# The last attention's projections as three products of split tokens and weights

## The diff under test

The weights of the last attention are cut into six pieces (k, v, four of q; 128 x 2 x 512 each). ScalarE writes each piece's high part in units 10 to 15 of the first routed layer. GpSimd subtracts and writes the low parts over the fp32 weights: three pieces ahead of its next norms, two after them, one between two rope additions. VectorE splits the turned tokens of each batch into high and low in place of one copy. A projection becomes three products per half of the features, six fp32r matmuls in place of two fp32 ones. The loads of the third and fourth weight blocks of the second routed layer wait until the seventh projection is done, since the high parts share their space.

```diff
+PIECES5 = [("k", 0), ("q", 0), ("v", 0), ("q", 1), ("q", 2), ("q", 3)]
+PIECE_HIGHS = {10: 0, 11: 1, 12: 2, 13: 3, 14: 4, 15: 5}
...
             for c in range(NCH):
+                if c == 2:
+                    sp.wait_ge(p5_done, PROJ5.index(("k", 1)) + 1)
                 sp.dma_start(*load_chunk(c, 0)).then_inc(in_dn[c], 16)
...
+            def piece_low(p):
+                pool.wait_ge(w0H_ready, E0 + 2 + p)
+                nc.gpsimd.tensor_tensor(piece5(p, wq5L, wkv5L), piece5(p, wq5, wkv5), high5(p).bitcast(F32),
+                                        ALU.subtract).then_inc(w0L_ready, 1)
+            for p in range(3):
+                piece_low(p)
             norm(8, 20, 1)
             norm(9, 22, 1)
             norm(10, 24, 1)
+            piece_low(3)
+            piece_low(4)
             rope_add(0)
+            piece_low(5)
             rope_add(1)
             norm(11, 21, 1)
...
+            def piece_high(p):
+                if p == 0:
+                    act.wait_ge(in_kv5, 16)
+                    act.wait_ge(in_w5, 16)
+                    act.wait_ge(w0L_ready, E0 + 1)
+                nc.scalar.activation(high5(p), piece5(p, wq5, wkv5), ACT.Copy).then_inc(w0H_ready, 1)
...
+                if u in PIECE_HIGHS:
+                    piece_high(PIECE_HIGHS[u])
...
+            def split_turned(n, b):
+                cols_ = slice(b * P, (b + 1) * P)
+                turned = ps[2][:, 0:KD * P].rearrange("p (k t) -> p k t", k=KD)
+                dve.wait_ge(xT_done, n)
+                then(nc.vector.tensor_copy(x5H[:, :, cols_], turned))
+                nc.vector.tensor_tensor(x5L[:, :, cols_], turned, x5H[:, :, cols_].bitcast(F32),
+                                        ALU.subtract).then_inc(xT_ready, 1)
...
-                    copy_batch(8, 0)
+                    split_turned(8, 0)
...
-            copy_batch(9, 1)
+            split_turned(9, 1)
...
-                over_tokens(ps[m % 2][:], i // NKV if kind == "q" else i, weights).then_inc(p5_done, 1)
+                p = PIECES5.index((kind, i % NKV if kind == "q" else 0))
+                pe.wait_ge(w0L_ready, E0 + 2 + p)
+                b = i // NKV if kind == "q" else i
+                high, low, tokens = high5(p), piece5(p, wq5L, wkv5L), slice(b * P, (b + 1) * P)
+                product3(ps[m % 2][:], [(x5H[:, k, tokens], x5L[:, k, tokens], high[:, k], low[:, k]) for k in range(KD)],
+                         True, True).then_inc(p5_done, 1)
```

More of the change, by code:

```diff
@@ L183, in perceiver @@
         wkv5 = at("wkv5", [P, KD, 2 * NKV * P], AT_QL)
+        wq5L = at("wq5L", [P, KD, NH * P], AT_CTX, F32R)
+        wkv5L = at("wkv5L", [P, KD, 2 * NKV * P], AT_QL, F32R)
+        wq5H = at("wq5H", [P, KD, NH * P], AT_V + 10 * KB, F32R)
+        x5L = at("x5L", [P, KD, B * P], AT_V + 26 * KB, F32R)
+        wv5H = at("wv5H", [P, KD, NKV * P], AT_V + 28 * KB, F32R)
+        wk5H = at("wk5H", [P, KD, NKV * P], AT_S1 + 28 * KB, F32R)
         hx = at("hx", [P, B, D], AT_MASK)
@@ L267, in perceiver @@
         xn = sb("xn", B, D)
+        x5H = at("x5H", [P, KD, B * P], small[0], F32R)
         xnT = sb("xnT", KD, B * P)
@@ L318, in query_bank, with piece5, high5 @@
             return PR[1] if u and u % 2 == 0 else PO
+        def piece5(p, q_weights, kv_weights):
+            kind, c = PIECES5[p]
+            return q_weights[:, :, c * GW:(c + 1) * GW] if kind == "q" else kv_weights[:, :, GW * (kind == "v"):][:, :, 0:GW]
+        def high5(p):
+            kind, c = PIECES5[p]
+            return wq5H[:, :, c * GW:(c + 1) * GW] if kind == "q" else (wv5H if kind == "v" else wk5H)[:]
         LG = (ps[4], ps[0])
@@ L2120, in _ @@
                     pe.wait_ge(xT_ready, 8)
-                    pe.wait_ge(in_kv5, 16)
                     project5(0)
                 if u == NU0 - 1:
-                    pe.wait_ge(in_w5, 16)
                     project5(1)
```

## What the kernel has to compute

```python
x = x + cross_attention(norm(x), ctx)      # 16 query heads, 2048 keys
x = x + linear_attention_swiglu(norm(x))
x = x + routed(norm(x))                    # shared expert + 8 experts, 256 wide ("first routed layer")
x = x + linear_branch(norm(x), ctx)
x = x + attention(norm(x))                 # 16 q heads, 4 k and 4 v heads of 128, rope ("last attention")
x = x + routed32(norm(x))                  # 32 experts, top 6, and a shared one

def attention(x):
    q, k, v = x @ q_kernel, x @ k_kernel, x @ v_kernel   # 256 -> 2048, 512, 512
    q, k = rope(q), rope(k)
    ...
```

## Where the time went without the edit

| | before |
|---|---|
| runs | 634.45, 635.18, 635.3 us |
| profiled execution's own time | 635.36 us |
| its span in the trace | 633.6 us |
| TensorE busy | 613.3 us (97%) |
| VectorE busy | 465.9 us (74%) |
| GpSimd busy | 391.2 us (62%) |
| ScalarE busy | 327.2 us (52%) |
| chain that ended last | TensorE 72%, VectorE 11%, GpSimd 8%, ScalarE 4% |

### One profiled run, no edit

The page is one execution under the profiler, slowest core; times in us unless marked ns, Lnnn a source line. Parts: engine busy times, 40 slices in busy tenths (PEclk is TensorE's granted clock), DMA queues, the critical chain, the costliest instruction groups (busy, mean ns, idle before and its releaser), DMA issues.

```text
span 633.6 us, 9334 instructions
## 1 busy us (share of the span) xinstructions
PE 613.3 (97%) x3112; PEld 462.9 (73%) x3112; DVE 465.9 (74%) x878; ACT 327.2 (52%) x753; POOL 391.2 (62%) x276
## 2 busy tenths in 40 slices
PE   8998998999999999999999999999999999999997
PEld 6666556768667586676866468878756679999997
DVE  5699887989889888899888955665796775433333
ACT  3665834908539075380660533465345754565652
POOL 2867798788768767687675810554142424877772
PEclk9999998999999999999999999999999999999999
DMA  8800000000000006000330007040092101545400
GB/s 304 326 1 1 0 2 1 2 0 28 7 1 2 1 2 266 0 1 1 134 149 2 2 0 315 17 184 1 1 388 94 46 25 58 195 155 180 164 3 17
DMA packets 12521, 48.62 MB, mean 77 GB/s; under 512 B 1856, under 2 KB 2240, under 8 KB 11200
## 3 DMA queue, kind: packets, MB, share of 16 engines
q1 hardware_dynamic: 12192, 47.58, 20.2%
q10 hardware_dynamic: 288, 0.53, 0.3%
HBM read 47.84 MB, written 0.26 MB: 76 GB/s over the span
## 4 chain that ended last, share of the span: by engine, by line
PE 72%; DVE 11%; POOL 8%; ACT 4%; issue 4%; DMA 0%; DVEq 0%; POOLq 0%; ACTq 0%
PE ps L1785 11%; PE ps L2062 7%; PE ps L2064 7%; PE ps L2063 7%; POOL psums L511 6%; PE ps L1774 3%; PE ps L1773 3%; PE ps L1772 3%; PE ps L2255 2%; PE ps L1689 2%; PE ps L2055 2%; PE ps L1963 2%; PE ps L1755 2%; PE ps L1730 2%; PE ps L1729 2%
## 5 line engine op out<-in xcount | busy, mean ns | idle before, releaser
L511 POOL TENSOR_TENSOR psums<-psums,S 128x512 f32<-128x512 f32 x108 | 142.8, 1322 | 14.6 <-POOL psums L511 0.4
L1785 PE MATMUL ps<-S,V 128*128 128x512 f32 x256 | 129.0, 592 | 0.3 <-ACT S L714 0.3
L1084 DVE SCALAR_TENSOR_TENSOR S<-ps,krstd,maskT 128x512 f32<-128x512 f32 x128 | 95.5, 747 | 25.3 <-PE ps L1774 22.0
L1772 PE MATMUL ps<-QH,KH 128*128 128x512 f32 x128 | 91.9, 718 | 1.0 <-DVE S L1084 1.0
L1110 DVE TENSOR_TENSOR S<-S,ps 128x512 f32<-128x512 f32 x128 | 79.1, 678 | 8.9 <-PE ps L1798 8.9
L714 ACT ACTIVATE S<-S 128x512 f32<-128x512 f32 x128 | 73.1, 635 | 7.0 <-DVE S L1110 7.0
L602 POOL TENSOR_TENSOR guL<-gu,guH 128x1408 fp32r<-128x1408 f32 x16 | 51.5, 3216 | 39.6 <-ACT guH L886 39.6
L1074 DVE TENSOR_TENSOR ps<-ps,S 128x512 f32<-128x512 f32 x104 | 71.6, 688 | 0.0
L1591 DVE SCALAR_TENSOR_TENSOR h<-ps,comb,sg 128x176 f32<-128x176 f32 x64 | 22.7, 396 | 60.1 <-ACT sg L902 60.0
L495 POOL TENSOR_TENSOR KL<-K,KH 128x512 fp32r<-128x512 f32 x32 | 42.1, 1317 | 28.9 <-ACT K L651 21.4
L1785 PEld LDWEIGHTS ps<-S,V 128*128 128x128 f32 x256 | 46.4, 189 | 14.6 <-issue 5.0
(11 more groups left out here) (277 smaller groups left out, 1625.2 us busy)
## 6 DMA issues: line engine op xcount, KB each, us to landing
gu<-in_gu SPq DMA_DIRECT2D x16, 704.0 KB, 4.6
dn<-in_down SPq DMA_DIRECT2D x12, 384.0 KB, 3.1
ctxF<-in_ctxT SPq DMA_DIRECT2D x8, 512.0 KB, 11.5
wo<-in_wo SPq DMA_DIRECT2D x2, 2048.0 KB, 9.7
w<-in_w SPq DMA_DIRECT2D x1, 2560.0 KB, 8.5
d<-in_d SPq DMA_DIRECT2D x1, 2304.0 KB, 15.0
wq<-in_wq SPq DMA_DIRECT2D x4, 512.0 KB, 12.3
wsw<-in_wsw SPq DMA_DIRECT2D x1, 2048.0 KB, 7.2
```

What stands on the lines that cost most here:

```text
L511: nc.gpsimd.tensor_tensor(psums[n % 2][:], S[:, 0, :] if j == 1 else psums[n % 2][:], S[:, j, :], ALU.add).then_inc(psum_step, 1)
L1084: nc.vector.scalar_tensor_tensor(out=S[:, j, :].rearrange("p (h q) -> p h q", h=GH), in0=SC[j % 3][:].rearrange("p (h q) -> p h q", h=GH), ...
L1772: mm(SC[j % 3][:], KH[:, keys], QH[:], start=True, stop=False)
L1785: last = mm(PO[:], V[n // 2 % 2][:, j, n % 2, :], S[:, j, :], start=(j == 0), stop=(j == NT - 1))
```

## Measured

The edit cost 1.0% of the run time.

The changed kernel takes 641.51 us (median of four runs, 640.51 to 641.81) beside 634.82 us for the kernel before, run beside it: a ratio of 1.0101, 95% interval 1.0089 to 1.0113. That is 6.7 us slower. The span of the profiled execution goes from 633.6 to 639.9 us.

A forecast was written before the change was run, and what follows sets the result against it. A VectorE chain leaning on GpSimd's in-order roots bounds the stage's end, TensorE only the stretch after about 476 us. 3.4 + 1.3 + 0.4 - 0.66 - 2.0 = 2.4 us, perhaps half a microsecond more: 638.0 us, between 635.9 and 640.3.

The forecast's parts named there:

- the first mechanism: End of the first routed layer: GpSimd works in order, so a root VectorE needs stands behind three subtractions; about 3.4 us.
- The saving of the shorter projections: Last attention's projections, 1.4 us instead of 1.72 us each: 2.0 us back in the TensorE-bound stretch, 0.66 us before VectorE's first rotations.
- one more VectorE pass: Splitting the second batch's tokens into high and low adds a pass on VectorE, costing about 0.4 us.
- The cost of the subtractions: Six GpSimd subtractions: 3.4 us waiting for the first root, 1.3 us for a later root, perhaps 0.5 us stretched VectorE passes.
- VectorE waits about 3.4 us for the first root: The reciprocal square root at 445.85 us stands behind three GpSimd subtractions and ends at 450.2; VectorE used it at 446.82.
- fit into the units: ScalarE's copies of the weight pieces, 1.05 us each, were taken to fit into TensorE's units of 2.3 us.
- VectorE passes stretched beside a busy GpSimd may add half a microsecond: VectorE passes running while GpSimd subtracts may take longer, adding half a microsecond beyond the 2.4 us sum.
- The second root comes some 1.3 us later still: The sixth subtraction stands before the second rope addition, so the root at 460.59 us comes some 1.3 us later still.
- Six projections in the TensorE-bound stretch give back 2.0 us, two ahead of the first rotations 0.66 us: Six projections after about 476 us save 0.33 us each, 2.0 us; two ahead of VectorE's first rotations give another 0.66 us.

## Review

### Why the prediction was wrong

The forecast was 638.0 us, slower; the kernel took 641.51 us, 6.7 us more than before. The direction and the first mechanism were right: small operations that VectorE needs queue behind the subtractions in GpSimd's order. Two groups of terms were mis-sized. The saving of the shorter projections was put at 0.66 + 2.0 us, less 0.4 us for one more VectorE pass, together 2.3 us; nothing of it could be measured, and this is the larger part of the miss. The cost of the subtractions was put at 3.4 + 1.3 + 0.5 = 5.2 us and measured 6.7 us.

- **The main cause** is the six GpSimd subtractions where they stand. With them left out and all the rest of the change kept, the kernel took 634.85 us, against 634.6 us for the kernel before and 641.51 us for the changed one: they cost 6.7 us, and the rest of the change costs and gains nothing measurable. Part of this is shown to be their place and not their work: with all six kept and the last three held back until one VectorE pass was done, the kernel took 638.42 us. A place that saves the other half was not tried.
- **"VectorE waits about 3.4 us for the first root": right.** The root started at 449.42 instead of 445.85 us, as GpSimd had three subtractions to finish first, and VectorE started the linear branch 3.2 us later than in the kernel before. Of these, 2.6 us go with the subtractions; the other 0.6 us are there without them too. By the traces they come from ScalarE's copies, which the forecast put at nothing ("fit into the units"): a copy of 1.05 us stands ahead of the one that TensorE's next product needs, which ran at 441.82 instead of 441.41 us. With the third subtraction alone left out, the root came at 446.63 us and the kernel took 638.42 us.
- **"VectorE passes stretched beside a busy GpSimd may add half a microsecond": a step that failed.** One pass alone, the normalisation of the first batch's tokens, went from 0.41 to 2.43 us. GpSimd's fourth subtraction had begun 0.07 us earlier, and the pass ended about when that was over: it was held up, and not stretched a little. With GpSimd made to wait until this pass was done, and all six subtractions kept, the pass took 0.41 us again and the kernel 638.42 us. The Trainium skill, "SBUF — State Buffer", section "Who interferes with whom", states that VectorE and GpSimd share a pair of ports, which a VectorE pass takes when it has two inputs in SBUF or runs in a mode with two ports (a pass like this one can), and which the first to start holds for its whole instruction while the other blocks. The trace agrees: 2.43 us beside a 2.4 us subtraction. The kernel before already showed such a pass on its path: 1.38 us for a sum that takes 0.48 us elsewhere, beside a rope addition of GpSimd.
- **What the forecast left out: the clock.** TensorE stood idle for 1.55 us up to 452.14 us and for 2.28 us ahead of the first batch's tokens, up to 457.02 us. The granted clock in the first projection behind it was 0.50, the lower level of 1.2 GHz, and its six matmuls came 0.43 us apart instead of 0.23 us, 1.2 us in all. With either idle time nearly gone the clock there was 1.00: the first was 0.22 us with the third subtraction left out (the second was still 2.11 us), and the second was 0.25 us with GpSimd held back (the first was still 1.55 us).
- **"The second root comes some 1.3 us later still": right.** Leaving out the sixth subtraction shortened the way from the first subtraction to that root from 25.7 to 24.5 us, and the kernel took 639.56 us.
- **"Six projections in the TensorE-bound stretch give back 2.0 us, two ahead of the first rotations 0.66 us": the step that failed most.** Each projection did get shorter, from 1.72 us to six times 0.23 us. Without the subtractions, the two early ones took back about 0.35 us: VectorE was 0.6 us late at the first batch's linear branch and 0.25 us late at the second's. The second batch's split tokens were ready 0.7 us late, 0.4 us of it the extra pass, as forecast. The fourth head group's scores then started 0.4 us early (480.08 against 480.52 us), which is 1.1 us for three projections. Behind that nothing more came back. The step from one head group's scores to the next stayed at 6.09 us, because ScalarE's copy of the turned queries stands behind a 1.37 us weight copy and became what the scores wait for; with the weight copy moved out of its way, the same step took 5.74 us. The 0.4 us are those of one trace of each; the runs (634.85 and 634.6 us) do not show them.

As a sum against the kernel without subtractions, from VectorE's timeline: 2.6 us at the linear branch, 1.7 us more by the tokens, 1.3 us more by the first rotation (the clock), 1.3 us more by the second batch's branch: 6.9 us, kept to the end (spans 639.9 and 633.1 us). These steps lean on one another, and so what the single repairs save (3.1 us with GpSimd held back, 3.1 us without the third subtraction, 1.2 us without the sixth) adds up to more than that.

### What to carry to other kernels

Work given to an engine with idle time costs nothing only if nothing short and urgent stands behind it in that engine's order: list the small operations of GpSimd that others wait for, and put each long one behind them. Then look which VectorE passes the long one will lie beside: a pass of 0.4 or 0.7 us that starts just behind a 2.4 or 3.3 us GpSimd operation can take the length of that operation. And before counting a shorter matmul as a gain, ask which copy or pass of another engine is ready just ahead of the next matmul; here ScalarE's copy of the turned queries was done only 0.05 to 0.2 us ahead of the scores, and shorter matmuls gained nothing behind it.

### What the runs showed of the hardware

- Some VectorE passes waited for a GpSimd operation that had started first. The normalising pass (one tensor from SBUF) took 2.43 us instead of 0.41 us. A pass with two inputs in SBUF took 0.95 instead of 0.41 us beside the second subtraction, and another 3.44 and 3.75 us instead of 0.69 us in the kernel before once its order was moved.
- Others did not wait beside the same subtractions: at 442 to 449 us passes that read PSUM kept their 0.42 us, and so did the norm's statistics (0.43 us), whose one input lies in SBUF. That an input lies in SBUF is therefore not enough. The first line is from the kernel before, the others from the changed one:

```profile
464.41 1.38 DVE L1429 SCALAR_TENSOR_TENSOR xres<-hx,rstd,xn 128x256 f32<-128x256 f32 x1
...
444.73 0.42 DVE L1390 TENSOR_TENSOR hT0L<-ps,hT0H 128x256 fp32r<-128x256 f32 x1 [0.73 <-ACT hT0H L881]
445.51 0.43 DVE L1452 BATCH_NORM_STATS2 stats<-xres 128x6 f32<-128x256 f32 x1
446.26 0.95 DVE L1459 TENSOR_TENSOR xn<-xres,rows 128x256 f32<-128x256 f32 x1
```

- After idle times of 1.55 and 2.28 us on TensorE the first projection ran at a granted clock of 0.50; the next one, from 462.1 us, had 1.00 again. With 1.56 and 2.29 us in another run it fell to 0.52; with 1.55 and 0.25 us, and with 0.22 and 2.11 us, it stayed at 1.00.
- A projection as three products per half, six fp32r matmuls of 512 columns at 0.23 us, takes 1.4 us against 1.72 us in fp32.
